# Second attention's loop over batches: projection and split wait one step later, a sum behind the split of the maxima, a small exponential ahead of a copy

**Trace summary.** How to read it: one execution, slowest core, us unless ns; L and a number is a source line. 1 busy time by engine, 2 the same in 40 slices (tenths; PEclk the granted TensorE clock), 3 DMA queues, 4 the chain that set the end, 5 groups by cost and what they waited for, 6 DMA issues and landing times. The chain is left out here.

```text
span 976.0 us, 14446 instructions
## 1 busy us (share of the span) xinstructions
PE 702.4 (72%) x5339; PEld 572.6 (59%) x5339; DVE 583.8 (60%) x1332; ACT 441.7 (45%) x907; POOL 85.2 (9%) x98
## 2 busy tenths in 40 slices
PE   3993887988852587353991368988888864749996
PEld 2442787987442367343881246877778864537775
DVE  4117999996275247231335854777787757565474
ACT  2332635543533546300552734554454543457584
POOL 0002202200000100132341020000000001000000
PEclk9997757798965679655996558999999996878998
DMA  5200080003300000002001051111101000000000
GB/s 165 40 0 0 2 149 2 1 2 123 133 1 30 36 1 1 0 25 82 23 32 54 8 200 44 44 45 44 33 19 37 1 1 1 1 0 1 1 22 22
DMA packets 36675, 34.85 MB, mean 36 GB/s; under 512 B 18448, under 2 KB 34704, under 8 KB 35840
## 3 DMA queue, kind: packets, MB, share of 16 engines
q1 hardware_dynamic: 35360, 31.38, 10.8%
q0 software_dynamic: 1248, 2.57, 0.8%
HBM read 20.32 MB, written 5.23 MB: 26 GB/s over the span
## 5 line engine op out<-in xcount | busy, mean ns | idle before, releaser
L2269 PE MATMUL PS<-VXF,PT 128*128 128x128 f32 x1024 | 134.1, 286 | 1.5 <-ACT PT L2291 1.5
L2269 PEld LDWEIGHTS PS<-VXF,PT 128*128 128x128 f32 x1024 | 122.6, 196 | 9.1 <-ACT PT L2291 1.9
L2377 DVE TENSOR_REDUCE MX<-PS 128x2 f32<-128x512 f32 x128 | 81.6, 683 | 37.0 <-PE PS L2233 37.0
L2291 ACT ACTIVATE PT<-PS 128x512 f32<-128x512 f32 x128 | 69.4, 596 | 24.3 <-PE PS L2238 24.2
L2306 ACT ACTIVATE UB<-PS 128x292 f32<-128x292 f32 x64 | 26.5, 414 | 76.8 <-PE PS L2269 76.8
L2230 PE MATMUL PS<-SPLIT 32*128 32x256 f32 x256 | 40.5, 332 | 9.4 <-DVE SPLIT L1291 8.7
L404 PE MATMUL PS<-XT,WT 128*128 x96 | 44.6, 622 | 1.0 <-ACT XT L290 1.0
L2233 PE MATMUL PS<-SPLIT 32*128 32x256 f32 x256 | 33.9, 349 | 4.8 <-DVE MX L2377 2.5
L1908 ACT ACTIVATE HT<-PS,PB 128x128 f32<-128x128 f32 x92 | 26.2, 368 | 24.5 <-PE PS L1866 20.0
L2604 ACT ACTIVATE PB<-PS,PB 128x512 f32<-128x512 f32 x48 | 33.0, 696 | 7.6 <-PE PS L2519 7.5
L2230 PEld LDWEIGHTS PS<-SPLIT 32*128 32x128 f32 x256 | 24.7, 187 | 19.6 <-issue 9.3
(11 more groups left out here) (471 smaller groups left out, 1743.0 us busy)
## 6 DMA issues: line engine op xcount, KB each, us to landing
SPLIT<-SPLIT SPq DMA_DIRECT2D x64, 128.0 KB, 2.1
PB<-in_pb SPq DMA_DIRECT2D x1, 5016.0 KB, 17.7
PB<-in_pd SPq DMA_DIRECT2D x1, 2888.0 KB, 10.5
X<-in_x SPq DMA_DIRECT2D x2, 1024.0 KB, 4.8
X<-fir_rows SPq DMA_DIRECT2D x2, 1024.0 KB, 6.4
TR<-fir_rows SPq DMA_DIRECT2D x2, 1024.0 KB, 8.6
PA<-in_pa SPq DMA_DIRECT2D x1, 1731.0 KB, 8.4
PC<-in_pc SPq DMA_DIRECT2D x1, 1560.0 KB, 6.4
```

Of the source, the lines that this page charges most:

```text
L2269: last = nc.tensor.matmul(PS[:, UM.bank(n), col:col + P], PT[:, k % 4, c, f * P:(f + 1) * P], v, start=(c == 0), stop=(c == 1))
L2291: nc.scalar.activation(PT[:, k % 4, :, :], PS[:, UM.bank(n), :].rearrange("p (c q) -> p c q", c=2), ACT.Exp).then_inc(c_act, 1)
L2377: nc.vector.tensor_reduce(MX[:, :, k], PS[:, UP_.bank(n), :].rearrange("p (f q) -> p f q", f=2), AX.X, ALU.max, negate=True).then_inc(p_dv ...
```

**Timings so far.**

| what | value |
|---|---|
| time, median of three runs (lowest to highest) | 990.09 us (986.54 to 991.46) |
| time of the profiled execution, and its span | 977.78 us, 976.0 us |
| busy over the span: TensorE, VectorE, ScalarE | 72%, 60%, 45% |
| pass 641.0 to 669.0 us: TensorE busy, VectorE busy, granted clock | 24.27 us, 21.50 us, 1.00 |
| pass 669.0 to 697.1 us: the same | 24.81 us, 21.05 us, 0.94 |
| pass 753.0 to 777.0 us (no projection): the same | 21.89 us, 20.04 us, 1.00 |

**Reference program.**

```python
q, k = heads(x @ Wq + bq), heads(x @ Wk + bk)   # one batch: 16 heads, 256 tokens
p = exp(q @ k.T - max_k(q @ k.T))               # the maximum is taken first, in scores of its own
u = p @ [v, key_part, 1]                        # 64 values, 8 key columns, one column of row sums
r = u[..., 72]
e = exp(c - max(c)); c = u[..., 64:72] / r + query_part   # the small exponential: 8 weights for a head
out = sum_r(u[..., r, :] * e[r] / (sum(e) * r))           # "weigh", then "sum"
```

**Change tried.** The projection of the batch after next is issued in step 1 instead of step 0. Its slot in the ring of four PSUM banks stands behind four maxima instead of two, so that it shares a bank with the maxima of head 2 and has to wait for their reduction; the scores that wait for the split, because they write its bank, are those of step 3 instead of step 2. The second sum of the finish moves from step 6 to step 7, where VectorE comes to it behind the split of the maxima. On ScalarE the small exponential stands ahead of the copy of weighted values in its step, where it stood behind.

```diff
--- before.py
+++ after.py
@@ -2135,7 +2135,7 @@
 
             LAST = H2 // 2 - 1
             ROUND = [("max", (k + 2) % H2) for k in range(H2)]
-            prep = ROUND[0:2] + [("qk", 0)] + ROUND[2:] + [("turn", 0)]
+            prep = ROUND[0:4] + [("qk", 0)] + ROUND[4:] + [("turn", 0)]
             main = []
             for i in range(H2 // 2):
                 main += [("exp", 2 * i), ("exp", 2 * i + 1)]
@@ -2144,7 +2144,7 @@
             main.append(("out", LAST))
             assert len(main) % 4 == 0
             finish = {0: [("start", 0)], 2: [("end", 0)], 3: [("weigh", 0)], 4: [("weigh", 1)], 5: [("sum", 0)],
-                      6: [("sum", 1)]}
+                      7: [("sum", 1)]}
             c_full, c_act = sem("c_full"), sem("c_act")
             p_full, p_dve = sem("p_full"), sem("p_dve")
             c_e_need, c_e, c_done = sem("c_e_need"), sem("c_e"), sem("c_done")
@@ -2156,19 +2156,21 @@
 
             SPLIT_BANK = UP_.bank(at_p[("qk", 0)])
 
-            def every_batch(scores, project_next, split_next, turn_max, weighted, finish_step):
+            def every_batch(scores, project_next, split_next, turn_max, weighted, finish_step, finish_early):
 
                 for b in [None] + list(range(B)):
                     after = 0 if b is None else b + 1
                     last = after == B
                     for i in range(H2 // 2):
                         scores(i, b, None if last else after)
-                        if i == 0 and after + 1 < B:
+                        if i == 1 and after + 1 < B:
                             project_next(after + 1)
-                        if i == 1 and after + 1 < B:
                             split_next(after + 1)
                         if b is None:
                             continue
+                        if b:
+                            for u in finish.get(i, ()):
+                                finish_early(u, b - 1)
                         if i and i < LAST:
                             weighted(i - 1, b)
                         if b:
@@ -2182,6 +2184,7 @@
                         weighted(LAST, b)
                 for steps in finish.values():
                     for u in steps:
+                        finish_early(u, B - 1)
                         finish_step(u, B - 1)
 
             nothing = lambda *_: None
@@ -2242,8 +2245,7 @@
                                     last.then_inc(c_full, 1)
 
                     def project_next(b):
-                        if b >= 2:
-                            UP_.wait_taken(pe, b - 2, at_p[("qk", 0)] + 12)
+                        UP_.wait_taken(pe, b - 1, 0)
                         project(PS[:, SPLIT_BANK, :], b).then_inc(split_full, 1)
 
                     def turn_max(p):
@@ -2274,7 +2276,7 @@
                     UP_.open_full(pe)
                     UM.open_full(pe)
                     keep_busy(UM.bank(0), pc("wq"), 3)
-                    every_batch(scores, project_next, nothing, turn_max, weighted, nothing)
+                    every_batch(scores, project_next, nothing, turn_max, weighted, nothing, nothing)
 
                 @block.scalar
                 def _(act):
@@ -2307,13 +2309,13 @@
                                              PS[:, UM.bank(n), :].rearrange("p (e c) -> p e c", e=4)[:, :, 0:VX],
                             ACT.Copy).then_inc(c_act, 1)
 
-                    def finish_step(u, b):
+                    def finish_early(u, b):
                         if u[0] == "end":
                             act.wait_ge(c_e_need, b + 1)
                             nc.scalar.activation(CM[:, :, :], CM[:, :, :], ACT.Exp).then_inc(c_e, 1)
 
                     UM.open(act, "A")
-                    every_batch(scores, project_next, nothing, nothing, weighted, finish_step)
+                    every_batch(scores, project_next, nothing, nothing, weighted, nothing, finish_early)
 
                 @block.vector
                 def _(dve):
@@ -2395,7 +2397,7 @@
 
                     UP_.open(dve, "V")
                     dve.sem_inc(c_done, 4)
-                    every_batch(scores, nothing, split_next, turn_max, nothing, finish_step)
+                    every_batch(scores, nothing, split_next, turn_max, nothing, finish_step, nothing)
 
             s5.close()
             s4.close()
```

**Estimate beforehand.** TensorE was taken to set the loop's pace, standing still at two places in a pass for VectorE. The terms 8.7 + 11.0 + 4 - 3 made about 21 us less, giving a forecast of 969 us, range 963 to 977 us.

**Effect.** Change in run time: -2.6%.

The kernel took 958.58 us (958.26 to 959.83, four executions) against 988.32 us before (985.04 to 991.46, four executions): a ratio of 0.9735 with a 95% interval of 0.9698 to 0.9772. Timed a second time beside other executions of the kernel before, it took 962.34 us (957.70 to 970.42, six executions) against 987.02 us (979.04 to 991.44): 0.9774, interval 0.9716 to 0.9831. The ratios are of the fast executions alone, so they are not the quotients of these medians. The forecast was 969 us, 963 to 977. The profiled execution took 958.38 us, with a span of 956.6 us.

What follows compares the result with a forecast made beforehand.

Steps and rivals of the forecast that it cites:

- two limits side by side: Follow-up predictions' theory for the loop: a pass ends at the later of TensorE, about 22.9 us plus stalls, and VectorE's way.
- The wait for the split: Step 2's scores waiting for the low part of VectorE's split, five times; claimed to go entirely, 8.7 us in all.
- The wait at the turn: Pass end, turn of the maxima waiting for their split: six times, 11.0 us; some 0.5 us per pass should stay.
- 20.4 expected: VectorE's time without idling from the start of a pass to the split maxima, put at about 20.4 us.
- 20.3 expected: TensorE's time to reach the turn in a pass once it no longer stalls in step 2, about 20.3 us.
- The projection's new wait for the first maximum: The moved projection's wait for the first maximum in the loop; claimed hidden behind step 1's scores, no size given.
- 3 us at the turn: Wait expected to stay at the turn, some 0.5 us in each pass, taken off the gain as 3 us.
- The slow stretches behind the stalls: Slow matmuls and scores after step 2's stall; claimed to go, about 1.5 us in each of three passes, 4 us.
- The strongest case to the other side: Denser stream granted the slow level through five passes: 40 steps cost 48 us, less 21, about 1017 us; slower: 0.02.
- the 21 us: The forecast's summed gain in the loop: 8.7 + 11.0 + 4 - 3, about 21 us less.

**Why the prediction of the loop held and the time fell outside the range.**

The main cause of the measured outcome: TensorE hardly stands still for VectorE any more in the second attention's loop over batches. From the first turn of the maxima to the last the loop took 186.3 us before (186.2 in a second trace) and 165.2 after (165.1). The six passes that finish a batch and take maxima went from 24.2 to 27.7 us each to 23.0. Tried in parts, that stretch took:

| what was moved | loop, us |
|---|---|
| nothing | 186.3, 186.2 |
| projection and wait for the split alone (the longest of ten executions) | 180.9 |
| sum and exponential alone | 172.5 |
| projection and sum | 169.9 |
| projection and exponential | 169.6 |
| all three | 165.2, 165.1 |

So the larger part came from what lets VectorE reach the split of the maxima sooner (13.8 us by itself), and moving the projection added 7.3 us to that, where alone it gave 5.4. Passes at full clock show how the parts join. A pass with a projection took 26.3 us before, 24.9 with the projection moved alone, 24.3 with the sum and the exponential moved alone, and 23.0 with all: the gains of 1.4 and 1.9 us add up to the 3.3 us of both. That is one chain of work through both engines and not two limits side by side: VectorE's maxima need the scores that stood behind the stall, so without the stall VectorE comes earlier too. In sums over the loop the sum and the exponential gave 11.5 us, the projection 5.8, and the slow stretches that went 3.8.

- **The wait for the split would go (8.7 us): right.** The split was ready 1.4 us before the scores that need its bank.
- **The wait at the turn would shrink (11.0 us) but leave 0.5 us in each pass: the direction right, the rest too large.** None was left in the six passes. In one of them VectorE had split the maxima 20.7 us after the pass began (20.4 expected), 0.26 us of which it waited for TensorE, and TensorE began the turn after 20.8 us (20.3 expected).
- **The projection's new wait for the first maximum would hide behind step 1's scores: right, but another new wait was put at nothing without a reason.** The projection waited once, 0.4 us. The scores of step 2, however, now write a bank whose maximum VectorE reduces only after the first steps of the finish; they waited 0.5 us in each pass, 3.1 us in six. The forecast had taken off 3 us at the turn. The same amount was lost at another place, so by luck this error did not show in the sum.
- **The slow stretches behind the stalls would go (4 us): right.** All listed waits of TensorE in the loop, the one ahead of the first turn included, fell from 23.7 to 7.3 us, which is 16.4 of the 21.1 us; most of the other 4.7 us is the clock. Before, three passes took 27.4 to 27.7 us and had a granted clock of 0.94, and two with the same stalls at full clock took 26.3 us; the three excesses of 1.2 to 1.4 us make 3.8 us (three times the forecast's 1.5 us would have been 4.5, not the 4 that it counted). After, it was 0.99 over the loop. The Trainium skill, "TensorE: Matmul & The Clock Gate", Part 1 on the clock gate, says that the throttled state is the default and activity releases it. The traces agree in direction: the stretches at 1.2 instead of 2.4 GHz stood behind waits of 1.7 to 2.0 us, and they went when the waits went. Which of the passes with such waits gets a slow stretch is not shown.
- **The strongest case to the other side, a denser stream granted the slow level: did not come about.** The loop's granted clock rose from 0.96 to 0.99.
- **The step that failed: taking the 21 us off one median of 990 us, with a range of only 14 us.** The loop gave 21.1 us, as summed. But the executions of both kernels vary, by 13 us for one and 15 us for the other, and the two traces of the kernel before show such a difference ahead of the loop: that kernel took 976.1 to 991.5 us over all its executions, with the loop at 186 us in both traces and the first turn at 587.4 us in one and 596.3 in the other. The 990 us stood near the upper end, and the four first executions of the changed kernel all stood at the lower end (its first turn at 587.7 us). The medians differ by 29.7 us, which is 8.6 us that no part of the loop explains; the second trace of the kernel before (986.57 us, near its median) was 8.6 us longer ahead of the loop than the changed kernel's first. Most of the difference between the two traces of the kernel before is the clock: in one stretch of the same matmuls ahead of the loop TensorE was busy 47.3 us at a granted clock of 0.78 against 41.0 us at 0.89. Whether the change makes the short executions likelier stays open. Timed again, the same changed kernel reached 966 and 970 us too. The warning lay open beforehand: the profiled execution had taken 977.78 us where the three timed ones took 986.54 to 991.46. A base of 978 to 991 us, as it was known then, less 21 us gives 957 to 970 us as the range that should have been written.
- **Behind the loop 1.4 us came on** (202.3 to 203.7 and 203.8 us, in two traces of each kernel). The last batch's pass took 35.0 us before and after, so the 1.4 us stand behind it, in the feed-forward. Why was not tried.

**What to carry to other kernels.**

Where two engines wait for each other in every pass, write down for both when they reach the place where they meet, with stalls and without. Judge single edits by passes that ran at the same granted clock: here their gains then added up exactly, 1.4 and 1.9 us to 3.3, while the totals of the loop (5.4 and 13.8 against 21.1) hid it behind slow stretches. When a bank's place in a ring moves, look for every later user of its new neighbours: a wait moves with it. And when a profiled execution lies 1% away from the timed ones, find out which stage varies before a forecast starts from either number.

**What the runs showed that was not expected.**

- A wait of TensorE of about 0.85 us in every pass left the granted clock at 0.99 over the whole loop, while with one of about 2.0 us in every pass (the projection alone moved, one trace, of the longest of ten executions) three of six passes ran partly at the slow level, at 1.3 to 1.6 us each.
- In a stage far ahead of the loop the same program was granted 0.87 in one execution and 0.73 in another over the stretch from 222 to 260 us, and reached the loop 8.9 us later. From the first turn on the two executions ran alike to 0.1 us.
